# Where three pieces of a decoder layer stand: weight rounding on VectorE, powers ahead of gathers, feed-forward rows started inside attention

## The chip, the cores and the metric

One core of a Trainium2 chip runs the whole layer in one launch. The metric is device time in microseconds (us), less is better. The kernel before takes 332.67 us (median of 3 runs, 332.55 to 332.74). The engines are TensorE (PE; its weight loads are PEld), VectorE (DVE), ScalarE (ACT), GpSimd (POOL) and SyncE (SP, whose queue issues the plain DMAs). Each works through its own instructions in order and waits on semaphores that others raise.

## The reference

`x` is 16 x 128 x 256 in float32 and passes three blocks, each with a layer norm ahead and a residual behind:

```
x = x + moe(_layernorm(x))          # 8 experts, top 2, capacity 192, and a shared expert
x = x + cross_attention(_layernorm(x), ctx)   # 16 samples, latent 64
x = x + ffn(_layernorm(x))          # D_FF = 1024

_bitlinear(x, w):  xn = rmsnorm(x)
                   xq = round(xn * 127/max|xn|) / (127/max|xn|)      # by row
                   wq = clip(round(w * s), -1, 1) / s, s = 1/mean|w| # by tensor
                   y  = xq @ wq
ffn(x)   = bitlinear(silu(bitlinear(x, w1)) * bitlinear(x, w2), w3)
```

Attention projects the context and x to 64 latent rows, takes a softmax over 256 x 256 scores, applies it, normalises over each sample, and projects back.

## The kernel before, in words

All of it is one program with a hand-written order for each engine. A wait is `wait_ge(semaphore, count)`; `free(engine, semaphore, count)` is the same for a buffer or PSUM bank that must be released.

**Expert stage.** The tokens go in 7 groups of 512 rows: one group of the shared expert, three of gathered expert rows, three more of the shared one. A loop over n works on group n+1 (`ahead`), n (`here`), n-1 (`back`) and n-2 (`last`). Weights are made ternary in three passes: scale and add the magic number (rounding), subtract the magic number, clip. `round_weights(m)` (L749) is the first on VectorE; the gate and up weights of the eight experts (`wg_f`, in `raw_region`, jobs 2 to 5) get it instead on ScalarE (L1194), between `rows_transposed(0)` and group 0's Silu (L1205). VectorE's product with the Silu result is L901. GpSimd gathers the twelve tiles of expert rows (L509), then takes a power (reciprocal root) for each group (`square_root(n)`, L515; its input is L918, its first reader L868), six ahead of `gather(0)` and the seventh behind it. Each `gather(p)` issues four indirect DMAs (L521) that bring a pair's expert outputs back; it needs the outputs of all expert groups in memory. After `gather(1)` GpSimd raises `y_here`, on which VectorE's `add_expert_rows` (L959) waits.

**Attention.** Eight pairs of samples, p from -1 to 9, again with `ahead`, `here`, `back`, `last` = p+1, p, p-1, p-2. By TensorE's lines: theta L1542, phi L1548, g L1557, transposes of the probabilities L1569, scores L1580, the product with g L1590, the projection back L1598, sample statistics L1607. VectorE: reciprocal sums L1025, sample statistics L1035 to L1037, centring L1039, scaling L1050 (it waits for GpSimd's power L598), row statistics L1089 to L1096, x out L1113. ScalarE: softmax scaling L1304, relu L1323, Exp L1339.

**Feed-forward.** Eight pairs of tiles, `ffn_step(n)` on each engine. For a pair: `row_stats` (VectorE L966, L969), `centre_rows` (GpSimd L544 to L548), `row_absmax` (VectorE L973), `row_scales` (GpSimd L554 to L565; the rows are rounded in L559), `transpose_rows_of` (TensorE L1502), `rows_back` (ScalarE L1274), and for each of its two tiles `up` (TensorE L1479, 8 matmuls into four banks), `gate` (ScalarE, Silu, L1251), `hidden` (VectorE L980), `hidden_absmax` (L985), `squares` (ScalarE L1262), `hidden_scales` (GpSimd L571 to L582), `whole_hidden` (ScalarE L1257), transposes L1491, `down` L1510. Pairs 0 and 1 are begun by `ffn_behind(p)`:

```
return {NP - 2: (-2,), NP - 1: (-1,), NP: (0,)}.get(p, ())
...
if p == NP:                 # TensorE and ScalarE
    ffn_step(-1)
    ffn_step(0)
for n in range(1, NP + 2):
    ffn_step(n)
```

So step 0 of the feed-forward part stands as one block between attention steps 8 and 9 (pair 7's last pieces are in step 9), on all four engines.

Of the kernel before, what the change touches and what calls it, by code (L numbers as in the profile page):

```python
# [35 lines left out]
def decoder_layer(  # L36
# [21 lines left out]
    XG = ST // G  # L58
# [11 lines left out]
    with ExitStack() as stack:  # L70
# [224 lines left out]
        wr_done = sem("wr_done")  # L295
# [46 lines left out]
        def ffn_behind(p):  # L342

            return {NP - 2: (-2,), NP - 1: (-1,), NP: (0,)}.get(p, ())

# [18 lines left out]

        def flat(ap, names):
            return ap.rearrange(f"p {names} -> p ({names})")
# [12 lines left out]

        def rounded(m):  # L380

            return 1 if m == DOWN_JOB else m - DOWN_JOB + 1

# [85 lines left out]
        def _(pool):  # L469
# [56 lines left out]
            for n in range(FIRST + XG + 2):  # L526
                square_root(n)
# [4 lines left out]
            for n in range(FIRST + XG + 2, NGR):  # L532
                square_root(n)
# [59 lines left out]
            for p in range(-1, NP + 2):  # L593
                ahead, here, _back, last = pairs_at(p)
                if last is not None:
                    pool.wait_ge(a_tvar, last + 1)
                    t = tst[:, last % 2]
                    nc.gpsimd.tensor_tensor(t[:, 4:5], t[:, 3:4], minus_half[:, 0:1], ALU.pow).then_inc(a_trstd, 1)  # L598
                if here is not None:
# [14 lines left out]
                for n in ffn_behind(p):  # L614
                    ffn_step(n)
# [5 lines left out]
        def _(dve):  # L621
# [238 lines left out]
            ahead_up(0)  # L860

# [159 lines left out]
            for p in range(-1, NP + 2):  # L1021
# [20 lines left out]
                if ahead is not None:  # L1042
                    dve.wait_ge(y_here, ahead + 1)
                    add_expert_rows(ahead, 0)
                if last is not None:
# [46 lines left out]
                if back is not None:  # L1092
# [5 lines left out]
                    dve.sem_inc(a_st, 1)  # L1098
                if ahead is not None:
# [15 lines left out]
                for n in ffn_behind(p):  # L1115
                    ffn_step(n)
# [5 lines left out]
        def _(act):  # L1122
# [42 lines left out]
            def less_magic(m):  # L1165
# [4 lines left out]
                elif m in GATE_UP_JOBS:  # L1170
                    act.wait_ge(wr_done, 2 * (m - GATE_UP_JOBS[0]) + 2)
                else:
                    act.wait_ge(wm_done, rounded(m))
# [17 lines left out]
            act.wait_ge(winv_done, 2)  # L1191
            for e in range(E):
                gate_up = flat(wg_f[:, e], "k n")
                nc.scalar.activation(gate_up, gate_up, ACT.Identity, bias=magic[:, 0:1],  # L1194
                                     scale=winv[:, C_WG + e:C_WG + e + 1]).then_inc(wr_done, 1)
# [75 lines left out]
            def rows_back(n):  # L1271
                act.wait_ge(f_t1, n + 1)
                free(act, f_up, 4 * (n - 1))
                nc.scalar.activation(fqT[:, n % 2].rearrange("p q k t -> p (q k t)"),  # L1274
                                     bank[4][:, n % 2 * H:(n % 2 + 1) * H].bitcast(F16), ACT.Identity,
# [21 lines left out]
            for p in range(-1, NP + 2):  # L1297
                ahead, here, back, last = pairs_at(p)
                if back is not None:
                    act.wait_ge(a_rinv, back + 1)  # L1300
                    for b in range(2):
# [3 lines left out]
                        ins.then_inc(a_pn, 1)  # L1305
                if here is not None:
# [352 lines left out]
```

## Time and profile before

| what | value |
|---|---|
| median of 3 runs | 332.67 us |
| profiled execution, its own time | 332.65 us |
| its span, first to last instruction | 330.4 us |
| busy: PE, DVE, ACT, POOL | 195.6, 222.8, 229.4, 144.2 us |
| mean granted TensorE clock | 0.739 |
| statistics of one pair (L966, L969) | 0.94 us |
| absolute maximum of one pair's rows (L973) | 0.67 us |
| clip of 128x2048 (L755, late attention) | 0.61 to 0.69 us |
| centring on GpSimd (L544 to L548) | 2.1 us, the rows themselves 1.04 |
| power on GpSimd in attention (L598) | 0.55 us |
| group 0's four Silu (L1205) | 1.10 us |
| Silu table load (at the first L1251) | 1.28 us |

Busy time is that of an engine's own instructions; the rest of the span it waits. The granted clock is 1.00 at TensorE's 2.4 GHz and 0.50 at 1.2 GHz; a mean between them is a mix of the two. In the timeline rows below, a bracket says how long the engine stood idle just before the row and what released it; "x8" is eight instructions merged in one row, the second number is the time that they took together.

### The profile page before, as it was taken

How to read it: one execution, taken by the hardware profiler on the slowest of the kernel's cores; microseconds unless marked ns; L12 is line 12 of the kernel's file. 1: busy time of each engine (PE TensorE's matmuls, PEld its weight loads, DVE VectorE, ACT ScalarE, POOL GpSimd, SP SyncE). 2: the span in 40 equal slices, each digit the busy share in tenths (PEclk: the TensorE clock that was granted, in tenths of full speed). 3: DMA queues.
4: the chain of work that ended last, by engine and by line, in shares of the span. 5: the costliest groups of instructions: out<-in, count | busy, mean ns of one | idle time of the engine just before them, and what ended most of it. 6: DMA issues, size and time to landing. Idle time of an engine off the chain costs nothing. (4 is left out here: it accounts for less than half of the span.)

```text
span 330.4 us, 4210 instructions
## 1 busy us (share of the span) xinstructions
PE 195.6 (59%) x1099; PEld 116.8 (35%) x1106; DVE 222.8 (67%) x627; ACT 229.4 (69%) x499; POOL 144.2 (44%) x263
## 2 busy tenths in 40 slices
PE   0950540564564622698866973926456787777764
PEld 0220430343343411466543642513113444444443
DVE  4569627938889647547879898442748768787621
ACT  1578898698888823677967787433618879798971
POOL 5640276011001283866664523263073776767330
PEclk9995555556777855656998597657758989789957
DMA  6999684900051131335433500000000000000010
GB/s 190 348 346 313 171 226 117 380 5 0 6 168 64 64 95 34 105 86 96 64 73 69 83 2 1 0 1 0 2 0 0 33 18 32 33 19 32 16 49 32
DMA packets 24775, 27.87 MB, mean 84 GB/s; under 512 B 3888, under 2 KB 21808, under 8 KB 24752
## 3 DMA queue, kind: packets, MB, share of 16 engines
q1 hardware_dynamic: 22640, 21.81, 21.3%
q0 software_dynamic: 2112, 5.79, 9.1%
q8 instruction: 9, 0.15, 0.2%
q14 instruction: 14, 0.11, 0.1%
HBM read 21.79 MB, written 5.80 MB: 84 GB/s over the span
## 5 line engine op out<-in xcount | busy, mean ns | idle before, releaser
L1479 PE MATMUL bank<-row_region,work_region 128*128 128x512 bf16 x121 | 34.8, 434 | 6.6 <-DVE work_region L980 4.2
L1389 PE MATMUL bank<-ident,work_region 128*128 128x128 f32 x56 | 15.2, 447 | 38.1 <-ACT work_region L1135 38.1
L521 POOL DMA_INDIRECT raw_region<-expert_rows,tok_slot x32 | 31.2, 975 | 14.3 <-issue 8.1
L1251 ACT ACTIVATE work_region<-bank,work_region 128x512 f32<-128x512 f32 x32 | 21.9, 687 | 16.8 <-PE bank L1479 9.1
L980 DVE TENSOR_TENSOR work_region<-bank,work_region 128x512 f32<-128x512 f32 x32 | 22.0, 690 | 15.7 <-ACT work_region L1251 15.0
L515 POOL TENSOR_TENSOR m<-m,minus_half 128x4 f32<-128x4 f32 x7 | 8.0, 1149 | 49.0 <-DVE m L918 49.0
L1510 PE MATMUL bank<-row_region,work_region 128*128 128x256 bf16 x128 | 21.6, 325 | 8.4 <-DVE work_region L991 6.0
L1389 PEld LDWEIGHTS bank<-ident,work_region 128*128 128x128 f32 x56 | 8.0, 202 | 43.9 <-ACT work_region L1135 43.9
L1479 PEld LDWEIGHTS bank<-row_region,work_region 128*128 128x128 bf16 x128 | 13.1, 111 | 25.4 <-issue 14.5
L509 POOL DMA_INDIRECT work_region<-centred_rows,slot_tok x12 | 11.8, 980 | 21.6 <-DVE slot_tok L836 18.2
L1339 ACT ACTIVATE work_region<-bank,work_region 128x256 f32<-128x256 f32 x32 | 14.7, 472 | 8.8 <-DVE work_region L1083 8.8
L1257 ACT ACTIVATE work_region<-work_region,magic 128x1024 f32<-128x1024 f32 x16 | 19.6, 1230 | 1.2 <-POOL work_region L580 1.2
L985 DVE TENSOR_REDUCE work_region<-work_region 128x1 f32<-128x1024 f32 x16 | 19.5, 1216 | 0.3
L544 POOL TENSOR_TENSOR work_region<-x_sb,work_region 128x512 f32<-128x512 f32 x8 | 8.3, 1040 | 24.6 <-issue 19.8
L1510 PEld LDWEIGHTS bank<-row_region,work_region 128*128 128x128 bf16 x128 | 13.6, 112 | 14.4 <-DVE work_region L991 7.3
L998 DVE SCALAR_TENSOR_TENSOR work_region<-bank,work_region,x_sb 128x256 f32<-128x256 f32 x16 | 7.7, 481 | 14.6 <-PE bank L1510 14.6
L1304 ACT ACTIVATE work_region<-work_region 128x256 f32<-128x256 f32 x32 | 13.6, 500 | 5.0 <-DVE work_region L1025 5.0
L1135 ACT ACTIVATE work_region<-work_region,magic,m 128x256 f32<-128x256 f32 x28 | 14.6, 593 | 3.2 <-DVE m L724 3.2
L1262 ACT ACTIVATE work_region<-work_region 128x1024 bf16<-128x1024 f32 x16 | 16.7, 1046 | 0.0
L959 DVE SCALAR_TENSOR_TENSOR x_sb<-raw_region,tok_w,x_sb 128x256 f32<-128x256 f32 x32 | 16.4, 558 | 0.0
L1491 PE MATMUL bank<-ident_half,work_region 128*128 128x128 f16 x128 | 11.2, 237 | 8.7 <-ACT work_region L1257 8.7
L1212 ACT ACTIVATE work_region<-work_region,magic,m 128x128 f32<-128x128 f32 x28 | 11.5, 490 | 6.8 <-DVE m L886 6.8
(255 smaller groups left out, 611.6 us busy)
## 6 DMA issues: line engine op xcount, KB each, us to landing
digit_region<-in_L_ffn_w_dram SPq DMA_DIRECT2D x3, 1024.0 KB, 7.1
centred_rows<-row_region SPq DMA_DIRECT2D x1, 2080.0 KB, 15.6
x_sb<-in_x_dram SPq DMA_DIRECT2D x4, 512.0 KB, 7.6
digit_region<-in_x_by_feature_dram SPq DMA_DIRECT2D x4, 512.0 KB, 8.4
raw_region<-in_L_attn_Wg_dram SPq DMA_DIRECT2D x1, 2048.0 KB, 13.7
work_region<-in_ctx_dram SPq DMA_DIRECT2D x8, 256.0 KB, 2.7
out_dram<-work_region SPq DMA_DIRECT2D x16, 128.0 KB, 1.7
expert_rows<-raw_region SPq DMA_DIRECT2D x3, 512.0 KB, 3.2
```

What stands on the lines that cost most here:

```text
L521: nc.gpsimd.indirect_dma_start(yg[:, k, j, :], None, y_dram, bass.IndirectOffsetOnAxis(ap=tok_slot[:, k, j:j + 1], axis=0)).then_inc(yg_in ...
L959: nc.vector.scalar_tensor_tensor(out=x_sb[:, j, :], in0=yg[:, k, j, :], scalar=tok_w[:, k, j:j + 1], in1=x_sb[:, j, :], op0=ALU.mult, op1= ...
L980: nc.vector.tensor_tensor(fh[:, j % 4, i * HALF:(i + 1) * HALF], bank[2 * i + 1][:, :], fsg[:, i, :], ALU.mult).then_inc(f_h, 1)
L985: nc.vector.tensor_reduce(fu[:, j // 2 % 2, 1, j % 2:j % 2 + 1], fh[:, j % 4, :], AX.X, ALU.max, apply_absolute_value=True).then_inc(f_ama ...
L1135: nc.scalar.activation(qm[:, n % 2, t, :], xn[:, n % 2, t, :], ACT.Identity, bias=magic[:, 0:1], scale=m1[:, n % 2, 4, t:t + 1]).then_inc( ...
L1251: nc.scalar.activation(fsg[:, i, :], bank[2 * i][:, :], ACT.Silu, scale=fx[:, n % 2, 7, q:q + 1]).then_inc(f_sg, 1)
L1257: nc.scalar.activation(fh[:, j % 4, :], fh[:, j % 4, :], ACT.Identity, bias=magic[:, 2:3], scale=fu[:, j // 2 % 2, 8, j % 2:j % 2 + 1]).th ...
L1262: nc.scalar.activation(fsq[:, j % 2, :], fh[:, j % 4, :], ACT.Square, accum_out=fu[:, j // 2 % 2, 0, j % 2:j % 2 + 1]).then_inc(f_sq, 1)
L1339: nc.scalar.activation(p_sb[:, here % 2, b, c, :], bank[2 + b][:, c * H:(c + 1) * H], ACT.Exp, bias=nmax[:, b, c:c + 1], accum_out=rsum[:, ...
L1389: ins = nc.tensor.transpose(bank[4 + t // 2][:, c:c + P], qm[:, n % 2, t, k * P:(k + 1) * P], ident[:, :])
L1479: ins = nc.tensor.matmul(bank[2 * i + u][:, :], fqT[:, n % 2, q, k, :], up_q[u][:, k, i * HALF:(i + 1) * HALF], start=(k == 0), stop=(k == ...
L1510: ins = nc.tensor.matmul(bank[7][:, j % 2 * H:(j % 2 + 1) * H], fhT[:, j % 2, k * P:(k + 1) * P], down_q[:, k, :], start=(k == 0), stop=(k ...
```

## The change

Four edits.

1. ScalarE's eight passes over `wg_f` are gone; VectorE does `round_weights(m)` for jobs 2 to 5 behind `ahead_up(0)`, ahead of the loop over groups. `less_magic` waits on VectorE's counter for all.
2. GpSimd issues all seven `square_root(n)` ahead of `gather(0)`.
3. `ffn_behind`, `ffn_step(-2)`, `(-1)` and `(0)` are gone. Their pieces stand singly in attention steps 7, 8 and 9.
4. Transposed rows of pairs 0 and 1 go to PSUM banks 3 and 2 (the score banks; TensorE waits for step 7's last Exp) and no longer to bank 4, where pair 7's probabilities are transposed.

```diff
+        def rows_bank(n):
+            b = bank[3 - n] if n < 2 else bank[4]
+            return b[:, n % 2 * H:(n % 2 + 1) * H].bitcast(F16)
...
# GpSimd
-            for n in range(FIRST + XG + 2):
+            for n in range(NGR):
                 square_root(n)
...
             gather(0)
-            for n in range(FIRST + XG + 2, NGR):
-                square_root(n)
             gather(1)
...
# GpSimd, attention step p, behind the power of pair `last`
+                if p == NP:
+                    row_scales(1)
+                if p == NP + 1:
+                    centre_rows(2)
...
# GpSimd, end of the step
-                for n in ffn_behind(p):
-                    ffn_step(n)
+                if p == NP - 1:
+                    centre_rows(0)
+                    centre_rows(1)
+                    row_scales(0)
...
# VectorE
             ahead_up(0)
+            for m in GATE_UP_JOBS:
+                round_weights(m)
...
# VectorE, ahead of L1050
+                if p == NP - 1:
+                    row_stats(0)
+                    row_stats(1)
+                if p == NP + 1:
+                    hidden(1)
...
# VectorE, behind L1096
+                if p == NP - 1:
+                    row_absmax(0)
+                    row_absmax(1)
+                if p == NP + 1:
+                    hidden_absmax(1)
...
# VectorE, end of the step, behind L1113
-                for n in ffn_behind(p):
-                    ffn_step(n)
+                if p == NP:
+                    hidden(0)
+                    hidden_absmax(0)
+                if p == NP + 1:
+                    row_stats(2)
...
# ScalarE
-            act.wait_ge(winv_done, 2)
-            for e in range(E):
-                gate_up = flat(wg_f[:, e], "k n")
-                nc.scalar.activation(gate_up, gate_up, ACT.Identity, bias=magic[:, 0:1],
-                                     scale=winv[:, C_WG + e:C_WG + e + 1]).then_inc(wr_done, 1)
...
# ScalarE, step p, behind the softmax scaling
+                if p == NP:
+                    rows_back(0)
...
# ScalarE, end of the step: Silu's table by an instruction of one element
+                if p == NP - 1:
+                    nc.scalar.activation(tst_act[:, 1:2], magic[:, 0:1], ACT.Silu, scale=0.0).then_inc(act_chain, 1)
                 if p == NP:
-                    ffn_step(-1)
-                    ffn_step(0)
+                    rows_back(1)
+                    gate(0)
+                    gate(1)
+            squares(0)
+            squares(1)
...
# TensorE, in up(j)
+                    if j == 0 and i == 1:
+                        pe.wait_ge(f_qT, 2)
...
# TensorE, in transpose_rows_of(n)
-                free(pe, f_qT, n)
+                if n < 2:
+                    pe.wait_ge(a_exp, 4 * NP)
+                else:
+                    free(pe, f_qT, n)
...
# TensorE, step 8: ahead of L1569, behind it, behind L1598, behind L1607
+                if p == NP:
+                    transpose_rows_of(0)
...
+                if p == NP:
+                    transpose_rows_of(1)
...
+                if p == NP:
+                    pe.wait_ge(a_tvar, NP - 1)
+                    up(0)
...
                 if p == NP:
-                    pe.wait_ge(a_pTsb, 2 * NP)
-                    pe.wait_ge(a_tvar, NP - 1)
-                    ffn_step(-1)
-                    ffn_step(0)
+                    up(1)
```

The order of instructions at three places; a row is a line of the kernel, the operation, output from inputs by region, the size and a count. The changed kernel has line numbers of its own.

VectorE at the start of the expert stage, before (`m` holds a group's scales, `raw_region` the expert weights):

```order
L732 TENSOR_SCALAR m<-m,wmean 128x4
L738 TENSOR_TENSOR m<-m 128x4
L901 TENSOR_TENSOR work_region<-bank,work_region 128x512
L904 TENSOR_TENSOR work_region<-work_region,snd_b 128x512
L909 TENSOR_REDUCE m<-work_region 128x4
L749 TENSOR_SCALAR raw_region<-raw_region,winv 128x256 x8
L917 TENSOR_TENSOR m<-m 128x4
L918 TENSOR_SCALAR m<-m 128x4
```

and now:

```order
L731 TENSOR_SCALAR m<-m,wmean 128x4
L737 TENSOR_TENSOR m<-m 128x4
L748 TENSOR_SCALAR raw_region<-raw_region,winv 128x512 x8
L902 TENSOR_TENSOR work_region<-bank,work_region 128x512
L905 TENSOR_TENSOR work_region<-work_region,snd_b 128x512
L910 TENSOR_REDUCE m<-work_region 128x4
L748 TENSOR_SCALAR raw_region<-raw_region,winv 128x256 x8
L918 TENSOR_TENSOR m<-m 128x4
L919 TENSOR_SCALAR m<-m 128x4
```

Eight 128x512 passes have come in between group 0's scales (L738 before, L737 now) and its product with Silu (L901 before, L902 now).

GpSimd from the gathers of expert rows (L509, now L504) on, before:

```order
L509 DMA work_region<-centred_rows,slot_tok 128x260 x12
L515 TENSOR_TENSOR m<-m,minus_half 128x4 x6
L521 DMA raw_region<-expert_rows,tok_slot 128x256 x4
L515 TENSOR_TENSOR m<-m,minus_half 128x4
L521 DMA raw_region<-expert_rows,tok_slot 128x256 x4
L608 TENSOR_TENSOR work_region<-work_region,minus_half 128x2
```

and now:

```order
L504 DMA work_region<-centred_rows,slot_tok 128x260 x12
L510 TENSOR_TENSOR m<-m,minus_half 128x4 x7
L516 DMA raw_region<-expert_rows,tok_slot 128x256 x8
L605 TENSOR_TENSOR work_region<-work_region,minus_half 128x2
L516 DMA raw_region<-expert_rows,tok_slot 128x256 x4
```

The seventh power has left the place between the first two fours of gathers and stands ahead of all eight.

TensorE, attention steps 7 (its end), 8 and 9 and the start of feed-forward step 1, before (L1502 row transposes, L1479 up, L1569 transposes of probabilities, L1590 product with g, L1598 projection, L1607 statistics):

```order
L1598 MATMUL bank<-work_region,out_w 128x256 x2
L1607 MATMUL bank<-work_region 128x2
L1569 MATMUL bank<-ident,work_region 128x128 x8
L1590 MATMUL bank<-work_region 64x256 x4
L1598 MATMUL bank<-work_region,out_w 128x256 x2
L1607 MATMUL bank<-work_region 128x2
L1502 MATMUL bank<-ident_half,work_region 128x128 x4
L1479 MATMUL bank<-row_region,work_region 128x512 x16
L1502 MATMUL bank<-ident_half,work_region 128x128 x4
L1598 MATMUL bank<-work_region,out_w 128x256 x2
L1479 MATMUL bank<-row_region,work_region 128x512 x16
L1491 MATMUL bank<-ident_half,work_region 128x128 x8
```

and now (the same as L1520, L1494, L1589, L1612, L1620, L1632):

```order
L1620 MATMUL bank<-work_region,out_w 128x256 x2
L1632 MATMUL bank<-work_region 128x2
L1520 MATMUL bank<-ident_half,work_region 128x128 x4
L1589 MATMUL bank<-ident,work_region 128x128 x8
L1520 MATMUL bank<-ident_half,work_region 128x128 x4
L1612 MATMUL bank<-work_region 64x256 x4
L1620 MATMUL bank<-work_region,out_w 128x256 x2
L1494 MATMUL bank<-row_region,work_region 128x512 x8
L1632 MATMUL bank<-work_region 128x2
L1494 MATMUL bank<-row_region,work_region 128x512 x8
L1620 MATMUL bank<-work_region,out_w 128x256 x2
L1494 MATMUL bank<-row_region,work_region 128x512 x16
```

Both row transposes have moved ahead of pair 7's product with g, `up(0)` ahead of its statistics, and only `up(1)` and the projection are left before step 1.

## Rows read from the trace of the kernel before

**Rows 1.** Chain of waits, late attention: start us, us, what.
```profile
231.00 8.36 issue
239.36 1.04 POOL work_region L544
```

**Rows 2.** Timeline, first expert stage: start us, us, engine line, [idle before <-releaser].
```profile
44.92 5.73 ACT L1194 ACTIVATE raw_region<-raw_region,magic,winv 128x512 f32<-128x512 f32 x8
...
51.69 0.69 DVE L901 TENSOR_TENSOR work_region<-bank,work_region 128x512 f32<-128x512 f32 x1 [6.48 <-ACT work_region L1205]
...
52.82 1.11 POOL L509 DMA_INDIRECT work_region<-centred_rows,slot_tok  x1 [0.30 <-issue]
...
56.28 1.96 POOL L515 TENSOR_TENSOR m<-m,minus_half 128x4 f32<-128x4 f32 x1 [2.36 <-DVE m L918]
...
60.93 0.15 DVE L868 TENSOR_TENSOR m<-m 128x4 f32<-128x4 f32 x1
```

**Rows 3.** L749, its two sizes: duration ns min/median/max, first and last start.
```profile
L749 DVE TENSOR_SCALAR raw_region<-raw_region,winv x8: 343/347/348, 53.7 to 55.6; 128x256 f32<-128x256 f32 x8
L749 DVE TENSOR_SCALAR digit_region<-digit_region,winv x3: 1270/1890/1891, 174.0 to 195.9; 128x2048 f32<-128x2048 f32 x3
```

**Rows 4.** Timeline, end of the expert stage, GpSimd and VectorE.
```profile
114.16 1.04 POOL L521 DMA_INDIRECT raw_region<-expert_rows,tok_slot  x1 [4.27 <-DMA expert_rows<-raw_region]
...
115.28 0.17 DVE L918 TENSOR_SCALAR m<-m 128x4 f32<-128x4 f32 x1
...
118.97 1.05 POOL L515 TENSOR_TENSOR m<-m,minus_half 128x4 f32<-128x4 f32 x1
...
124.04 0.95 POOL L521 DMA_INDIRECT raw_region<-expert_rows,tok_slot  x1 [0.30 <-issue]
...
126.86 1.67 DVE L959 SCALAR_TENSOR_TENSOR x_sb<-raw_region,tok_w,x_sb 128x256 f32<-128x256 f32 x4
```

**Rows 5.** Timeline, attention step 7, VectorE and TensorE.
```profile
204.29 0.99 DVE L1036 TENSOR_TENSOR work_region<-work_region 128x1 f32<-128x1 f32 x1
...
205.63 1.94 PE L1557 MATMUL bank<-g_w,work_region 128*128 128x64 f32 x8 [1.47 <-DVE work_region L1037]
...
213.86 0.21 DVE L1096 SCALAR_TENSOR_TENSOR work_region<-work_region 128x1 f32<-128x1 f32 x1
```

**Rows 6.** Timeline, attention step 8, GpSimd, VectorE and TensorE.
```profile
216.37 0.20 POOL L554 TENSOR_TENSOR work_region<-work_region 128x2 f32<-128x2 f32 x1 [8.17 <-DVE work_region L973]
...
218.07 0.94 POOL L559 TENSOR_SCALAR work_region<-work_region 128x256 f32<-128x256 f32 x2
...
222.43 0.48 DVE L1050 SCALAR_TENSOR_TENSOR work_region<-bank,work_region 128x256 f32<-128x256 f32 x1 [4.30 <-POOL work_region L598]
...
223.06 1.98 PE L1590 MATMUL bank<-work_region 128*64 128x256 f32 x8 [2.80 <-DVE work_region L1050]
```

**Rows 7.** Page, costliest groups: count, then busy us, mean ns, idle before.
```profile
L1479 PE MATMUL bank<-row_region,work_region 128*128 128x512 bf16 x121 | 34.8, 434 | 6.6 <-DVE work_region L980 4.2
...
L1251 ACT ACTIVATE work_region<-bank,work_region 128x512 f32<-128x512 f32 x32 | 21.9, 687 | 16.8 <-PE bank L1479 9.1
...
L985 DVE TENSOR_REDUCE work_region<-work_region 128x1 f32<-128x1024 f32 x16 | 19.5, 1216 | 0.3
```

**Rows 8.** Timeline, step 9 and feed-forward step 1.
```profile
243.11 1.22 PE L1598 MATMUL bank<-work_region,out_w 64*128 64x256 f32 x4 [7.10 <-ACT work_region L1323]
...
245.18 0.67 DVE L973 TENSOR_REDUCE work_region<-work_region 128x2 f32<-128x512 f32 x1
...
246.96 0.69 DVE L980 TENSOR_TENSOR work_region<-bank,work_region 128x512 f32<-128x512 f32 x1 [1.11 <-ACT work_region L1251]
...
247.59 0.94 POOL L559 TENSOR_SCALAR work_region<-work_region 128x256 f32<-128x256 f32 x2
...
252.38 0.39 PE L1502 MATMUL bank<-ident_half,work_region 128*128 128x128 f16 x4
```

**Rows 9.** Stretch table: length, busy us of each engine, TensorE clock, DMA share, GB/s.
```profile
244.30:330.40 86.10, 61.86 (x388) 35.29 (x392) 56.84 (x94) 63.59 (x86) 46.06 (x135) 0.84 0.08 25
```

More of the change, by code:

```diff
@@ L294, in decoder_layer @@
         sw_round = sem("sw_round")
-        wr_done = sem("wr_done")
         xg_in = [sem(f"xg_in{g}") for g in range(XG)]
@@ L340, in ffn_pair @@
             return n if 0 <= n < NP else None
-        def ffn_behind(p):
-            return {NP - 2: (-2,), NP - 1: (-1,), NP: (0,)}.get(p, ())
         AW = 6 + 3 + 6
@@ L378, in decoder_layer @@
         GATE_UP_JOBS, DOWN_JOB = (2, 3, 4, 5), 6
-        def rounded(m):
-            return 1 if m == DOWN_JOB else m - DOWN_JOB + 1
         FFN_ABS_AT = {0: 0, 1: 1, 2: 2}
@@ L1169, in less_magic @@
                     act.wait_ge(sw_round, m + 1)
-                elif m in GATE_UP_JOBS:
-                    act.wait_ge(wr_done, 2 * (m - GATE_UP_JOBS[0]) + 2)
                 else:
-                    act.wait_ge(wm_done, rounded(m))
+                    act.wait_ge(wm_done, m - 1)
                 nc.scalar.activation(whole, raw, ACT.Identity, bias=magic[:, 1:2]).then_inc(wi_done, 1)
@@ L1273, in rows_back @@
                 free(act, f_up, 4 * (n - 1))
-                nc.scalar.activation(fqT[:, n % 2].rearrange("p q k t -> p (q k t)"),
-                                     bank[4][:, n % 2 * H:(n % 2 + 1) * H].bitcast(F16), ACT.Identity,
+                nc.scalar.activation(fqT[:, n % 2].rearrange("p q k t -> p (q k t)"), rows_bank(n), ACT.Identity,
                                      bias=magic[:, 3:4]).then_inc(f_qT, 1)
@@ L1496, in transpose_rows_of @@
                 pe.wait_ge(f_qm, 2 * n + 2)
-                free(pe, f_qT, n)
-                to = bank[4][:, n % 2 * H:(n % 2 + 1) * H].bitcast(F16)
+                if n < 2:
+                    pe.wait_ge(a_exp, 4 * NP)
+                else:
+                    free(pe, f_qT, n)
+                to = rows_bank(n)
                 for q in range(2):
```

## The prediction

> **What bounds the kernel now.** I read three views. First the chain of waits: late in attention it holds a piece of 8.36 us in which the engine waits for nothing that the profile shows, up to 239.36, where GpSimd begins to centre pair 2's rows [rows 1]. No engine is saturated there; each stage is a relay through four in-order queues, so what counts is the last wait of each stage. Then the rows of the first expert stage: ScalarE spends 44.92 to 50.65 on eight roundings (L1194), and VectorE idles 6.48 us before L901 at 51.69, that is from 45.21, because ScalarE's Silu is queued behind those roundings [rows 2]. Last, the rows from 203 us to the first full feed-forward step (244 us), where the third part of the change lies.
>
> **Part 1, rounding on VectorE.** Removed from ScalarE: eight 128x512 passes. Added on VectorE, at 45.21 where it idles: eight of the same size in tensor_scalar form. The trace has that form at 128x256 (348 ns at most) and at 128x2048 (1270 ns undisturbed) [rows 3]. A straight line between them gives 0.48 us for 128x512; back to back the next starts some 0.07 us before the end, so 0.41 us each and 3.3 us for eight. They end at 48.5. Silu now runs under them, so L901 starts at 48.4 to 48.5 in place of 51.69: **-3.3 us**. Everything behind it in the stage (squares, the four subtractions of the magic number, rounding of the down weights, group 1's rows) keeps its order and moves along. Bounds: if the pass has no fast mode, the nearest row is L980's 0.69 us for 512 elements with one PSUM input [rows 8]: 8 x 0.69 = 5.5, L901 at 50.7, -1.0. If it cost nothing, Silu (1.1 us) would set it and the gain would be 5.3, but no row is below 348 ns for half the size, so -3.4 is the end.
>
> What else hangs on these passes: GpSimd is issuing its twelve gathers until 53.93 (L509 at 52.82, 1.11 long) and its first power is queued behind them. That power ran from 56.28 for 1.96 us and its result was first used at 60.93 (L868), now wanted at 57.6 [rows 2]. Undisturbed gathers leave it free at 53.9, so it ends by 55.9: no cost.
> If the passes kept GpSimd from working for their 3.3 us, the gathers would end at 57.2, the power at 58.2 to 59.2, and 0.6 to 1.6 us of the gain would go. The one row where both meet speaks against most of it: the last gather overlaps the down weights' passes and took 1.11 us against 0.95 for one that meets nothing, and the passes' durations spread over only 343 to 348 ns [rows 2 to 4].
> The Trainium skill (SBUF — State Buffer, "SBUF: two separate sides") has such a rule: a VectorE instruction in a 2-port mode holds the port pair it shares with GpSimd for its whole length, and a DMA issued by GpSimd cannot write its descriptors meanwhile. By that rule the sum would be some 1.1 us smaller; by the overlapping rows it stays.
>
> **Part 2, the seventh power ahead of the gathers.** Its input is ready at 115.45 (L918) but GpSimd runs four gathers from 114.16, so it starts at 118.97 [rows 4]. Now it starts at 115.5, and VectorE and ScalarE finish the last shared groups up to 3 us earlier. But all eight gathers now stand behind it. Before, eight gathers and the power took 114.16 to 124.99; now the power ends at 116.6, the gathers start at 116.7 and, at their pitch of 1.25 us, end at 126.5. The token that lets VectorE add expert rows follows the eighth gather. VectorE began that at 126.86, set by its own work; now it is ready at 123.9 and waits for the token until 126.6. Gain **-0.2 us** (bounds 0 and -0.5); the other 3 us turn into that wait.
>
> **Part 3, pairs 0 and 1 made ready inside attention steps 7, 8, 9.** Three places.
> Step 7. Statistics of pair 0 (0.94 us) leave the end of step 6, and GpSimd's centring no longer runs against VectorE's L1036 (0.99 us for one element per partition). TensorE waited 1.47 us for that value before L1557 at 205.63 [rows 5]. Now it is there before L1548 ends: -1.47 us up to L1096, which ends at 212.6 and not 214.07. The four statistics now in the step (1.9 us) lie under TensorE's transposes and scores.
> Step 8. TensorE's L1590 of pair 7 ran at 223.06, released by L1050 (VectorE had idled 4.30 us for GpSimd's power), because that power stood behind row scales and centring from 216.37 on [rows 6]. New order on GpSimd: scales of pair 0, power, scales of pair 1. After 212.6: absolute maximum 0.67; row scales until both rows are rounded 2.64 (216.37 to 219.01) and 0.55 more to their end; the weights' clip, which now runs beside them, may hold them 0.6; power 0.6; scales of pair 1 to rounded rows 2.64; total with the small gaps 220.5. TensorE has pair 1's transposes (0.6) ahead of L1590, which starts at 221.1: -2.0 in all so far. The power is no longer last; the rounding of pair 1's rows is. The Silu table load falls into ScalarE's idle time before step 8.
> Steps 8 and 9. Before, 20.05 us pass from L1590 to L1598 at 243.11 [rows 6, 8], since all of feed-forward step 0 lies between. New path: L1590 and L1598 3.1; up(0) eight matmuls of 434 ns (L1479's mean) 3.4; last Silu half 0.69 and product 0.69; absolute maximum 1.2; pair 7's statistics and centring 0.95; hidden(1)'s two halves 1.7; L1050 0.4; relu 0.5 [rows 6 to 8]. Sum 12.6, hence L1598 at 233.8: -9.3. up(1) runs under the absolute maximum.
> Given back at the first full step: L973 of pair 2 (245.18 before) has to wait for xout, new statistics 0.9 and GpSimd's centring 1.04, about 238.0, so it moves only -7.2. The 1.11 us that VectorE idled behind it, before L980 at 246.96, is no longer waited, so the products move **-8.2**. GpSimd's rows for pair 2 were rounded at 248.53 and used at 252.38 (L1502) [rows 8]; now GpSimd begins that chain at 236.9 in place of 239.36 and delivers at 245.0, against 244.1 wanted. The 3.9 us of cover are used up; ScalarE's own queue reaches the copy of these rows at 245.7, so it costs at most 0.4. With up(1) at the higher TensorE clock 0.3 comes back, with both ups 2 us. I take **-8.5** (bounds -7.8 and -10.2).
>
> **Sum**, against the profiled execution's own 332.65 us (span 330.4 and 2.25 around it; the median of the runs is 332.67): -3.3 - 0.2 - 8.5 = -12.0, so **320.6 us**. The steady feed-forward steps and the tail keep their work.
>
> **Rivals.**
> 1. The port: the passes hold the gathers. Price 1.1, 321.7 us. For: the first power took 1.96 us where the seventh took 1.05, with a VectorE pass beside it. Against: the 1.11 us row. Chance 0.10.
> 2. GpSimd paces the feed-forward steps, so that only its own start counts: 239.36 to 236.9, less one pair of queue places, about -3 for part 3: 332.65 - 3.3 - 0.2 - 3.0 = 326.1 us. For: its cover of 3.9 us is gone. Against: it is busy 46 of 86 us there [rows 9]. Chance 0.13.
> 3. Part 3 gives nothing: what is put into the queues ahead of pair 7 (transposes 0.6, up(0) and up(1) 6.8, VectorE's 4) delays pair 7 by as much as step 0 did; only parts 1 and 2 are left, 329.1 us. Against: most of the 20.05 us were idle. Chance 0.06.
> 4. Slower: the new spacing keeps TensorE at its lower level (1.2 GHz, 0.50 in the rows) through the feed-forward stage. It is busy 61.86 of 86.10 us at a granted 0.84 [rows 9]; at 0.50 that is 103.9, so the stage would be 17.8 longer and the kernel 338.4 us. It decides once the stage's clock is under 61.86 x 0.84 / 98.1 = 0.53. Nothing in the rows takes work from TensorE in this stage. Chance 0.03.
> 5. It does not do what it says: none of the three places moves, 332.6 us. Chance 0.01.
>
> **How the numbers follow.** The forecast has 0.67, the rest (a wait that I have not seen, most likely between cases 1 and 3) 0.10. 0.2% (0.7 us) is about what a measurement of this kernel can tell from no change. Faster 0.96, within 0.2% 0.01, slower 0.03. Range: the forecast's own terms run from -3.4 - 0.5 - 10.2 = -14.1 (318.6) to -1.0 - 0 - 7.8 = -8.8 (323.9). Every later matmul may meet another clock level; eight of L1479 at the mean take 3.5 us and with another level less, so I allow 2 us below, 316.6, and reach above to rival 2, 326.1.
>
> **What the profile after would show.** Part 1: L901's successor near 48.5 with VectorE busy ahead of it. Part 2: the power at once after its input, and a wait for the token before the first expert rows. Part 3: no 1.47 us wait in step 7; L1590 of pair 7 released by the rounding of pair 1's rows; some 12.6 us from it to the last L1598; rows of pair 2 rounded barely in time. I would be wrong if the first passes take over 0.5 us each, if TensorE waits between L1502 and L1590 for more than 1 us, or if the full steps themselves become longer.

## The result, and the profile after

The changed kernel takes 314.15 us (median of 4 runs, 313.40 to 316.18) against 332.61 us for the kernel before on the same chip: ratio 0.951, 95% interval 0.946 to 0.956, so 16.3 us less (14.7 to 17.8). The two medians alone would say 18.5 us, because the kernel before runs from 328.1 to 333.1 us and its first three executions, from one of which the forecast started, lie at the long end. By the ratio, 314.15 us stand for a kernel before of 330.3 us; its medians in the three later sets are 331.09, 330.30 and 330.47. Forecast were 12.0 less, 320.6 us, range 316.6 to 326.1. The sign was right; the time lies below the range.

The profiled execution took 313.4 us with a span of 311.5 us, where before had 330.4 us. PE is busy 193.8 us, DVE 225.4, ACT 224.5, POOL 145.3; the mean granted TensorE clock is 0.752. Nearly the same work fits into less time: waits have gone.

**Part 1.** Timeline of the changed kernel, first expert stage, VectorE and then GpSimd (start us, us, engine line, idle before), against [rows 2]:

```profile
44.64 3.25 DVE L748 TENSOR_SCALAR raw_region<-raw_region,winv 128x512 f32<-128x512 f32 x8
47.80 0.68 DVE L902 TENSOR_TENSOR work_region<-bank,work_region 128x512 f32<-128x512 f32 x1
...
49.85 2.54 DVE L748 TENSOR_SCALAR raw_region<-raw_region,winv 128x256 f32<-128x256 f32 x8
...
57.69 0.15 DVE L869 TENSOR_TENSOR m<-m 128x4 f32<-128x4 f32 x1
```

```profile
43.79 1.03 POOL L504 DMA_INDIRECT work_region<-centred_rows,slot_tok  x1 [0.30 <-issue]
45.12 1.30 POOL L504 DMA_INDIRECT work_region<-centred_rows,slot_tok  x1 [0.31 <-issue]
46.73 1.28 POOL L504 DMA_INDIRECT work_region<-centred_rows,slot_tok  x1 [0.30 <-issue]
48.31 0.95 POOL L504 DMA_INDIRECT work_region<-centred_rows,slot_tok  x1 [0.31 <-issue]
...
53.32 1.60 POOL L504 DMA_INDIRECT work_region<-centred_rows,slot_tok  x1 [0.30 <-issue]
54.95 1.05 POOL L510 TENSOR_TENSOR m<-m,minus_half 128x4 f32<-128x4 f32 x1
```

The eight passes take 3.25 us and are followed at once by L902, which is the L901 that stood at 51.69: 3.9 us earlier, of which 0.48 was there already before any changed instruction (L737 starts at 44.56, its L738 of before at 45.04). The two gathers that ran beside the passes took 1.30 and 1.28 us in place of 0.95. VectorE paid a little as well: the eight 128x256 passes behind them took 2.54 us, and before

```profile
53.74 2.18 DVE L749 TENSOR_SCALAR raw_region<-raw_region,winv 128x256 f32<-128x256 f32 x8
```

The last of the twelve gathers took 1.60 us (1.11 before). The power behind it still ended at 56.00; its result is first used at 57.69, 3.2 us earlier than before, and that row waited for nothing.

**Part 2.** The same kernel at the end of the expert stage, GpSimd and then VectorE, against [rows 4]:

```profile
111.82 1.01 POOL L510 TENSOR_TENSOR m<-m,minus_half 128x4 f32<-128x4 f32 x1 [5.03 <-DVE m L919]
112.99 1.04 POOL L516 DMA_INDIRECT raw_region<-expert_rows,tok_slot  x1 [0.17 <-issue]
...
120.59 0.96 POOL L516 DMA_INDIRECT raw_region<-expert_rows,tok_slot  x1 [0.30 <-issue]
121.85 0.94 POOL L516 DMA_INDIRECT raw_region<-expert_rows,tok_slot  x1 [0.30 <-issue]
```

```profile
120.24 1.67 DVE L960 SCALAR_TENSOR_TENSOR x_sb<-raw_region,tok_w,x_sb 128x256 f32<-128x256 f32 x4
...
124.66 1.67 DVE L960 SCALAR_TENSOR_TENSOR x_sb<-raw_region,tok_w,x_sb 128x256 f32<-128x256 f32 x4 [0.59 <-POOLq L608]
```

The forecast wanted VectorE to wait for a token behind the eighth gather. VectorE starts at 120.24 with no wait in front of it, while the seventh gather has not begun and the eighth ends at 122.79. Only the second pair's rows wait, 0.59 us.

**Part 3.** The same kernel from attention step 7 to the first full feed-forward step: TensorE, then VectorE, against [rows 5, 6, 8]:

```profile
199.23 1.08 PE L1575 MATMUL bank<-g_w,work_region 128*128 128x64 f32 x8 [0.19 <-DVE work_region L1038]
...
212.53 0.61 PE L1520 MATMUL bank<-ident_half,work_region 128*128 128x128 f16 x4 [1.47 <-POOL work_region L552]
213.07 1.98 PE L1612 MATMUL bank<-work_region 128*64 128x256 f32 x8
...
216.14 3.14 PE L1494 MATMUL bank<-row_region,work_region 128*128 128x512 bf16 x8
...
224.91 0.70 PE L1620 MATMUL bank<-work_region,out_w 64*128 64x256 f32 x4 [3.10 <-ACT work_region L1331]
...
235.67 0.57 PE L1520 MATMUL bank<-ident_half,work_region 128*128 128x128 f16 x4 [0.80 <-POOL work_region L552]
```

```profile
204.30 0.21 DVE L1102 SCALAR_TENSOR_TENSOR work_region<-work_region 128x1 f32<-128x1 f32 x1
...
228.63 0.69 DVE L974 TENSOR_REDUCE work_region<-work_region 128x2 f32<-128x512 f32 x1 [1.15 <-POOL work_region L537]
229.24 1.31 DVE L981 TENSOR_TENSOR work_region<-bank,work_region 128x512 f32<-128x512 f32 x2
```

L1575 (before: L1557) waits 0.19 us and not 1.47. L1612 (L1590) comes right behind the transposes of pair 1's rows, which had waited for GpSimd's rounding, as forecast. From it to the last L1620 (L1598) pass 11.84 us (20.05 before, 12.6 forecast). TensorE waits 0.80 us for pair 2's rows, where the forecast had let this cost 0.4 at most.

### The profile page after: what moved, and what is told of

Same layout as the page of the kernel before. It is cut to its first block, busy times and chain, and to the rows that moved or that the text cites. A ratio compares the mean times of both kernels' runs of the same rounds, so it can differ in the third digit from the quotient of the medians.

```text
span 311.5 us, 4220 instructions
## 1 busy us (share of the span) xinstructions
PE 193.8 (62%) x1106; PEld 114.5 (37%) x1106; DVE 225.4 (72%) x635; ACT 224.5 (72%) x492; POOL 145.3 (47%) x263
## 4 chain that ended last, share of the span: by engine, by line
POOL 19%; DVE 18%; PE 18%; issue 15%; ACT 12%; SPq 10%; DMA 6%; POOLq 0%; DVEq 0%; ACTq 0%
POOL raw_region L516 5%; SPq L416 5%; PE bank L1494 4%; DMA x_sb<-in_x_dram 3%; SPq L417 3%; ACT work_region L1149 2%; PE bank L1528 2%; PE bank L1402 2%; DVE work_region L981 2%; ACT work_region L1219 2%; PE bank L1575 2%; ACT work_region L1258 2%; POOL work_region L552 2%; ACT work_region L1227 2%; DVE m L719 1%
## 5 line engine op out<-in xcount | busy, mean ns | idle before, releaser
L1494 PE MATMUL bank<-row_region,work_region 128*128 128x512 bf16 x128 | 37.7, 445 | 3.2 <-DVE work_region L981 3.1
L510 POOL TENSOR_TENSOR m<-m,minus_half 128x4 f32<-128x4 f32 x7 | 7.1, 1013 | 50.8 <-DVE m L919 50.8
L1528 PE MATMUL bank<-row_region,work_region 128*128 128x256 bf16 x128 | 20.0, 309 | 6.9 <-DVE work_region L992 4.5
L504 POOL DMA_INDIRECT work_region<-centred_rows,slot_tok x12 | 13.0, 1086 | 21.1 <-DVE slot_tok L835 17.8
L1494 PEld LDWEIGHTS bank<-row_region,work_region 128*128 128x128 bf16 x128 | 13.2, 112 | 23.8 <-issue 14.1
L1347 ACT ACTIVATE work_region<-bank,work_region 128x256 f32<-128x256 f32 x32 | 14.7, 472 | 7.5 <-DVE work_region L1089 7.5
L1269 ACT ACTIVATE work_region<-work_region 128x1024 bf16<-128x1024 f32 x16 | 16.7, 1043 | 0.0
L1506 PE MATMUL bank<-ident_half,work_region 128*128 128x128 f16 x128 | 10.3, 226 | 9.8 <-ACT work_region L1264 9.8
L1326 ACT ACTIVATE work_region<-bank 128x512 f32<-128x512 f32 x16 | 9.2, 595 | 7.2 <-PE bank L1589 7.2
```

The source lines that it names most:

```text
L1269: nc.scalar.activation(fsq[:, j % 2, :], fh[:, j % 4, :], ACT.Square, accum_out=fu[:, j // 2 % 2, 0, j % 2:j % 2 + 1]).then_inc(f_sq, 1)
L1494: ins = nc.tensor.matmul(bank[2 * i + u][:, :], fqT[:, n % 2, q, k, :], up_q[u][:, k, i * HALF:(i + 1) * HALF], start=(k == 0), stop=(k == ...
L1528: ins = nc.tensor.matmul(bank[7][:, j % 2 * H:(j % 2 + 1) * H], fhT[:, j % 2, k * P:(k + 1) * P], down_q[:, k, :], start=(k == 0), stop=(k ...
```

## The experiments

Each ran in five rounds beside the kernel before. A kernel's own line numbers differ by a few; its rows are named by before's or after's line in brackets. First the three parts, each alone in the kernel before.

**Part 1 alone**: `for m in GATE_UP_JOBS: round_weights(m)` behind VectorE's `ahead_up(0)`, ScalarE's eight passes gone.

> The kernel before with the first part alone: the eight 128x512 roundings of the gate and up weights on VectorE instead of ScalarE. The forecast's own term says 3.3 us less (8 x 0.41), so a ratio of about 0.990. The changed kernel's trace showed its first L902 3.9 us earlier, of which about 0.45 us was already there before any changed instruction, so 3.4 us: the same number. If VectorE's passes held back the gathers in a way that costs later, the gain would be 2 us or less. If the whole excess over the forecast came from this part, the gain would be 7 us or more.

Ratio 0.992 (0.988 to 0.996), 2.7 us less (1.5 to 4.0). Its L903 (L901) starts at 47.87, and the first expert rows at 123.42 in place of 126.86 [rows 4]: 3.4 us, or 3.0 without the 0.42 us by which this run was ahead before any changed instruction (its L738 at 44.62 and not 45.04). The interval holds the forecast's 3.3.

**Part 2 alone**:

```
-            for n in range(FIRST + XG + 2):
+            for n in range(NGR):
                 square_root(n)
...
             gather(0)
-            for n in range(FIRST + XG + 2, NGR):
-                square_root(n)
             gather(1)
```

> The kernel before with the second part alone: all seven powers ahead of the first gather. Theory of the forecast: 0.2 us less, since VectorE would still wait for the eighth gather. Rival, from the changed kernel's trace: the first L960 there came at 120.24 while the second pair's gathers were still being issued, so the token comes with the first pair's gathers alone; then the first L960 here starts about 3 us earlier than 126.86, and 1 to 3 us of it reach the end.

Ratio 0.991 (0.988 to 0.995), 3.0 us less (1.8 to 4.1): as much as part 1, and not the forecast 0.2. Timeline of this kernel, GpSimd and then VectorE (L957 is L959 of before):

```profile
123.17 0.95 POOL L521 DMA_INDIRECT raw_region<-expert_rows,tok_slot  x1 [0.30 <-issue]
124.42 0.95 POOL L521 DMA_INDIRECT raw_region<-expert_rows,tok_slot  x1 [0.30 <-issue]
125.68 0.95 POOL L521 DMA_INDIRECT raw_region<-expert_rows,tok_slot  x1 [0.30 <-issue]
```

```profile
124.08 1.67 DVE L957 SCALAR_TENSOR_TENSOR x_sb<-raw_region,tok_w,x_sb 128x256 f32<-128x256 f32 x4
...
128.69 1.67 DVE L957 SCALAR_TENSOR_TENSOR x_sb<-raw_region,tok_w,x_sb 128x256 f32<-128x256 f32 x4 [0.78 <-POOLq L609]
```

The gathers' times are those forecast (the last ends at 126.63). The step from them to the token is what failed: VectorE starts at 124.08, 2.8 us earlier than before and 2.5 ahead of that end.

**Part 3 alone** (the changed kernel with parts 1 and 2 taken back).

> The kernel before with the third part alone: the feed-forward rows of two pairs piece by piece in steps 7 to 9. The forecast's term: 8.5 us less (7.8 to 10.2). From the two traces read together: 3.4 us in step 7 and 8 stood at a higher granted clock of TensorE in the changed kernel, so if that clock belongs to this part, the gain is 12 to 14 us and the scores of step 7 (L1575) take about 1.1 us here too; if the clock belongs to the first part or to chance, they take about 1.9 us and the gain is 8 to 10 us.

Ratio 0.968 (0.963 to 0.972), 10.8 us less (9.2 to 12.4). The g matmuls of step 7 (its L1583; the expectation calls them scores) took 1.97 us, the half clock, which by the expectation went with 8 to 10 us; 10.8 lies between its two branches, and the interval touches both. The three parts give 2.7 + 3.0 + 10.8 = 16.5 us, against 16.3 for the changed kernel, and 14.7 when it ran again (below). They add up within what the runs can tell; an interaction of up to some 3 us is not excluded.

**The statistics put back** to the end of step 6, in the changed kernel:

```
                 if p == NP - 1:
-                    row_stats(0)
                     row_stats(1)
...
+                if p == NP - 2:
+                    row_stats(0)
                 if p == NP:
                     hidden(0)
```

> The changed kernel with one piece put back: VectorE's statistics of the first pair's rows stand at the end of step 6 again, as before the change, and no longer at the start of step 7. Theory A: the 1.47 us wait of TensorE in step 7 comes back, and with it the half clock of step 7 and 8, so this kernel takes 3 to 5 us more than the changed one. Theory B: the wait comes back alone and the clock stays where it is, 1 to 1.6 us more. Theory C: the clock level there has nothing to do with that wait, and the statistics' move was worth nothing: within 0.5 us of the changed kernel.

Ratio 0.954 (0.949 to 0.959). To place it, the changed kernel ran again.

> The changed kernel itself, unaltered, as the yardstick for the three edits that run beside it and for the run with the statistics put back: it should give its ratio of 0.951 again. If it comes out at 0.954, then the 1.5 us by which the run with the statistics put back was longer is mostly the difference between two days, and theory C holds there.

Ratio 0.956 (0.949 to 0.962), 14.7 us less (12.7 to 16.7). So the statistics' return costs nothing that the medians can tell, though its profiled span is 1.5 us longer (314.1 and 312.6). Theory A falls with its price of 3 to 5 us, although its condition, the whole wait, was not met; between B and C it stays open. TensorE in step 7 of the run with the statistics put back, and its VectorE row of L1037 (L1036 of before):

```profile
199.33 1.09 PE L1576 MATMUL bank<-g_w,work_region 128*128 128x64 f32 x4 [0.65 <-DVE work_region L1038]
```

```profile
198.83 0.16 DVE L1037 TENSOR_TENSOR work_region<-work_region 128x1 f32<-128x1 f32 x1
```

The wait is 0.65 us and not 1.47. What is missing, 0.8 us, is the VectorE operation on one element that took 0.99 us in before [rows 5] and takes 0.16 here: GpSimd's centring, which ran against it, is not back. In before it stood here:

```profile
204.23 1.04 POOL L544 TENSOR_TENSOR work_region<-x_sb,work_region 128x512 f32<-128x512 f32 x1 [4.00 <-DVE work_region L969]
```

VectorE's L1036 started at 204.29, 0.06 us behind it, and ended 0.01 us behind its end. It took 0.99, with the same two offsets, in both other kernels that centre there (parts 1 and 2 alone). By the Trainium skill (SBUF — State Buffer, "SBUF: two separate sides"), VectorE and GpSimd share a port pair, and whichever starts first holds it for its whole instruction when VectorE reads two SBUF inputs against a GpSimd operation that reads SBUF. These rows agree: the 0.8 us come and go with the centring.

The same program also shows how far TensorE's clock moves between executions. First row from the changed kernel run again, to be read against 199.23 above:

```profile
197.90 1.97 PE L1575 MATMUL bank<-g_w,work_region 128*128 128x64 f32 x8
```

One program, and step 7 is at half clock here and at full clock there. Step 7 (from one start of L1102 to the next) took 10.10 us in the one and 7.64 in the other, yet L1102 of pair 7 starts at 205.22 and 204.30: most was made up for in earlier steps. So "3.4 us of clock in step 7", which I read out of the first two traces, is no gain of the change.

The profile with the statistics put back says more than its median. From the first expert rows to L1102 of pair 7 it took 86.5 us, as long as in the three kernels with the old order there (85.5 to 87.0), while the changed kernel's two profiles took 84.1 and 84.4; TensorE ran its step 7 at the half clock from the g matmuls to the product with g (1.83 us for its L1613, 1.08 and 1.09 for L1612 in the other two). In the next stretch, to pair 7's L1620, it got 0.9 to 1.0 us back (19.72 against 20.61 and 20.72). One profile does not settle whether the statistics' place does this.

**What the late rows cost.** Three edits on the changed kernel. The first moves `transpose_rows_of(1)` on TensorE:

```
-                if p == NP:
-                    transpose_rows_of(1)
...
                     ins.then_inc(a_tx, 1)
+                if p == NP:
+                    transpose_rows_of(1)
```

> The changed kernel with TensorE's transposes of pair 1's rows behind L1612 of pair 7. In the changed kernel's trace L1612 starts at 213.07, right behind those transposes, which waited 1.47 us for GpSimd's rounding, while ScalarE's copy, the other thing it needs, ended at 211.7. If the rounding of pair 1's rows is the last wait of step 8, as the forecast said, L1612 starts 1.3 us earlier and the end comes 1 to 1.3 us earlier. Rival: the transposes, now between L1612 and the output projection, hold up the feed-forward matmuls by as much, and the time is the same.

Ratio 0.953 (0.946 to 0.959), 0.6 us under the changed kernel run beside it, so not told apart from it. Locally it does more than expected: L1610 (L1612) starts 1.9 us earlier than in that run, so the rounding of pair 1's rows was the last wait of step 8, and pair 7's L1620 starts at 223.23 against 225.94. The second group of pair 2's up matmuls then is the place where it is lost; first the run beside it, then this one (matmuls, and the stretch of 12 us: length, busy us of PE, PEld, DVE, ACT, POOL, TensorE clock, DMA share, GB/s):

```profile
231.09 1.89 PE L1494 MATMUL bank<-row_region,work_region 128*128 128x512 bf16 x8 [0.95 <-DVE work_region L981]
...
226.00:238.00 12.00, 7.95 (x37) 3.46 (x38) 9.69 (x19) 8.73 (x14) 7.68 (x22) 0.81 0.00 0
```

```profile
228.91 3.57 PE L1494 MATMUL bank<-row_region,work_region 128*128 128x512 bf16 x8 [0.93 <-DVE work_region L981]
...
223.50:235.50 12.00, 8.90 (x32) 2.99 (x32) 8.23 (x15) 6.80 (x12) 7.38 (x21) 0.61 0.00 0
```

Eight matmuls at the half level take 3.57 us instead of 1.89: a lead of 2.2 us ahead of them, 0.5 behind. From L1620 to the end TensorE is granted 0.80 in place of 0.88, and the span is 0.5 us longer than the other's (313.1 and 312.6). Whether the edit brings the lower clock on or only met it stays open: the two profiles of all three edits together (below) hold it too and were granted 0.84 over that stretch, the changed kernel's two, part 3 alone and the next run 0.88 without it; but the two last kernels, which hold it as well, got 0.90, and the run with the statistics put back 0.85 without it.

**Pair 2's rows earlier**: `row_stats(2)` ahead of `hidden(0)` on VectorE, `centre_rows(2)` behind `row_scales(1)` on GpSimd, both at p == NP instead of NP + 1.

> The changed kernel with pair 2's statistics (VectorE) and centring (GpSimd) made at the end of step 8 and no longer at the end of step 9. GpSimd idled 9.5 us there. If, as the forecast said, pair 2's rows set the start of the full feed-forward steps (VectorE waited 1.15 us for the centring at 228.63 and TensorE 0.80 us for the rounded rows at 235.67), the waits go and the end comes 1 to 2.5 us earlier. Rival: VectorE's 1 us of statistics ahead of the first product delays the path to pair 7's L1620 by up to 1 us, since VectorE waits there only 0.21 and 1.69 us, and the net is nothing.

Ratio 0.944 (0.937 to 0.950), 2.8 us under the changed kernel beside it; its highest run (313.38 us) lies below that kernel's lowest (313.92). Its rows, TensorE's transposes of pair 2's rows and VectorE's absolute maximum:

```profile
234.77 0.39 PE L1518 MATMUL bank<-ident_half,work_region 128*128 128x128 f16 x4
```

```profile
227.90 0.68 DVE L973 TENSOR_REDUCE work_region<-work_region 128x2 f32<-128x512 f32 x1
```

Neither waits any more (0.80 and 1.15 us above), and the maximum comes 1.8 us earlier (229.66 in the run beside it) though pair 7's L1618 (L1620) did not move (225.83). From that L1618 to the end pass 85.4 us (86.7 in the run beside it), so the profiles show 1.3 of the 2.8 us. The start of the full steps does pass to the end, as the forecast's third term assumed.

**All three**, the third on ScalarE, ahead of pair 7's relu:

```
                     gate(1)
-            squares(0)
+                    squares(0)
             squares(1)
```

> Both edits, and ScalarE's first squares of the hidden rows ahead of pair 7's relu instead of behind it (ScalarE idled 1.90 us before that relu). If the three are waits in series, the sum: 2.5 to 4 us less than the changed kernel. Rival: GpSimd's and VectorE's own work in the feed-forward steps paces them, so that what starts earlier waits in the first full step; then 1 us or less.

> The kernel of the run with all three edits, unaltered, as the yardstick for the next edit and to see how far its ratio of 0.9434 repeats. If the gain over the changed kernel is real it gives 0.940 to 0.947.

Ratios 0.943 (0.938 to 0.949) and 0.947 (0.943 to 0.952): 3.8 us under the changed kernel in the first set, and the second time at the edge of what it was to give. Against pair 2's rows earlier alone (312.84 us) the three edits are 1.0 us lower, which the runs do not tell apart, so the first and the third edit are not shown to be worth anything. Two more edits on top. The first, on TensorE in `up` and on VectorE at p == NP (`mix_stats` is the matmul that stood behind `up(0)`, `less_mean` the four operations on its result); the second moves `hidden(1)` behind the normalization.

```
                     if j == 0 and i == 1:
+                        mix_stats(NP - 1)
                         pe.wait_ge(f_qT, 2)
...
                     row_stats(2)
+                    less_mean(NP - 1)
                     hidden(0)
```

> The three edits, and one more: the small matmul that mixes pair 7's statistics stands between the halves of up(0) instead of behind up(0), and VectorE's four operations on them (0.9 us) stand at the end of step 8, where it idled 1.69 us before its first product, instead of behind hidden(0). If the last attention step is the path, pair 7's L1620 comes 0.5 to 1 us earlier and so does the end. Rival: hidden(1) still stands ahead of the step that lets relu begin, so nothing moves.

> As the last one, and hidden(1) (two products, 1.3 us) behind VectorE's normalization of pair 7 instead of ahead of it. The chain to pair 7's L1620 is then 1.5 to 2.3 us shorter than with the three edits alone, and the second pair's feed-forward matmuls start as much earlier. If the start of the full feed-forward steps is what sets the end, it comes 1 to 2 us earlier; if VectorE's queue (11 us of work in 14 us there) has become the path, 0.5 us or less.

Ratios 0.941 (0.937 to 0.945) and 0.944 (0.940 to 0.948), beside 0.947 for the three edits in the same set. Rows of the first, TensorE and then VectorE (L1026 is L1038 of after):

```profile
217.41 0.35 PE L1492 MATMUL bank<-work_region 128*128 128x2 f32 x2
...
224.76 0.70 PE L1631 MATMUL bank<-work_region,out_w 64*128 64x256 f32 x4 [2.34 <-ACT work_region L1332]
```

```profile
218.47 0.92 DVE L1026 SCALAR_TENSOR_TENSOR work_region<-work_region 128x1 f32<-128x1 f32 x1
```

The mixing comes at 217.41, but L1631 (L1620) at 224.76, later than 223.67 with the three edits alone, and in the second kernel at 224.71: the attention part got no shorter, against both expectations. In the first, VectorE is full there (from 216.38 to 230 no gap over 0.3 us), and one of its small operations runs against GpSimd again (0.92 us). In the second, VectorE's scaling (its L1055, L1050 of before) does come earlier, at 222.33 where the first kernel has it at 223.78, but relu (L1332) stands in ScalarE's queue behind the squares that the third edit put ahead of it:

```profile
222.33 0.47 DVE L1055 SCALAR_TENSOR_TENSOR work_region<-bank,work_region 128x256 f32<-128x256 f32 x1
...
223.22 1.05 ACT L1270 ACTIVATE work_region<-work_region 128x1024 bf16<-128x1024 f32 x1
...
224.26 0.40 ACT L1332 ACTIVATE work_region<-work_region 128x256 f32<-128x256 f32 x1
```

From there to the end the two kernels took 83.6 and 84.0 us at a granted 0.90, the three edits 86.0 at 0.84. The intervals of 0.947 and 0.941 overlap, so it stays open whether these edits are worth anything. The kernel with the first of them has the lowest ratio of all that ran (median 311.29 us; the second's is 311.28), and its interval lies below both of the changed kernel's.

## Why the forecast missed, step by step

A table of what each step was to give and gave, in us. Part 3 is split at three places: from the first expert rows to L1102 of pair 7 (L1096), from there to the last L1620 (L1598), and from there to the end. Its measured values are means over three profiles of each kind: the attention part unchanged (before, parts 1 and 2 alone: 86.5, 29.9, 86.0) and changed (part 3 alone, the changed kernel twice: 84.1, 20.8, 86.7).

| step | forecast | measured |
|---|---|---|
| part 1 | -3.3 | -2.7 (-4.0 to -1.5); in the trace -3.4 at L903, -3.0 at the first expert rows |
| part 2 | -0.2 (0 to -0.5) | -3.0 (-4.1 to -1.8) |
| part 3 | -8.5 (-7.8 to -10.2) | -10.8 (-12.4 to -9.2) |
| up to L1102 of pair 7 | -1.5 | -2.3 |
| to the last L1620 | -7.8 | -9.1 |
| from there on, given back | +0.8 | +0.7 |

**Part 2 is the step that failed**, and with 2.8 us it is the largest error in a term of the change. "The token that lets VectorE add expert rows follows the eighth gather" is true of the order in which the code is written: `gather(0)`, `gather(1)`, a wait for the first pair's data, the token. The rows show that GpSimd's queue gave the token while three gathers had yet to finish on the engine. By the code, what holds the token is then only the landing of the first pair's rows; the runs show no more than that it was there by 124.08, since VectorE did not wait for it. I had put "the other 3 us" into a wait that no row of before showed, and gave it bounds of half a microsecond. The gain is the idle time in this row of before's VectorE, behind the power of [rows 4]. With the power ahead of the gathers it is gone, and 2.8 of its 3.04 us are still there at the first expert rows:

```profile
120.06 0.16 DVE L868 TENSOR_TENSOR m<-m 128x4 f32<-128x4 f32 x1 [3.04 <-POOL m L515]
```

VectorE did wait 0.78 us for the second pair's token; the gain measured at the end, 3.0 us (1.8 to 4.1), does not tell whether that cost anything.

**Part 3, right in mechanism and 2.3 us too small.** The wait in step 7 fell from 1.47 to 0.19. L1612 behind the rounding of pair 1's rows, the late rows of pair 2 and the amount given back came as forecast. Mis-sized are two terms. The path from L1590 to the last L1598: 12.6 forecast, 11.84, 11.91 and 11.96 measured; the two products of `hidden(1)` ran back to back in 1.28 us, with their Silu already done, where I had 1.7. And it was set against 20.05 us before, the shortest of the three profiles with the old order (21.92 and 20.23 in the other two). The rest is the stretch up to L1102, 2.3 us shorter where the wait gave 1.3. The mean granted clock over it is 0.74 in the three old ones and 0.74, 0.70 and 0.76 in the new ones, so the clock's mean does not explain it; this 1.0 us stays open. The six other profiles with the new order took 84.1 to 85.9 us, which makes the mean of nine 84.5 and the open rest 0.7.

**Part 1, right within its interval.** The passes took 0.41 us each, as from the two neighbouring sizes. Of the rivals, that of the port showed in small: two gathers were held up by 0.35 us each and the eight 128x256 passes took 0.36 us longer, and the power's result was still there ahead of its reader. The row that the prediction set against this rival (1.11 us, [rows 2]) says little, for that gather and the passes overlap by 0.19 us only (53.74 to 53.93); rivals 2 and 3, with less gain, are out by the 10.8 us of part 3 alone, and TensorE was granted 0.88 in the feed-forward stage, not 0.50.

**The start of the sum.** The forecast took its 12.0 us off 332.65 us, one execution at the long end of the kernel before. By the ratio the level was 330.3, so some 2 of the 6.5 us between 320.6 and 314.15 come from there and not from the change. Neither this nor part 2 alone would have put the time outside the range, which begins at 316.6: less the 2.8 us of part 2 the forecast would have been 317.8.

The chances do not add up either: the forecast, the rest and the five rivals give 1.10, and the 0.96 for faster comes out only with one of the two 0.10 left out. The 0.10 for cases that I had not seen was placed between rivals 1 and 3, above the forecast. The error lay on the other side: no bound of mine allowed that an assumed new wait would not come.

## What to carry to other kernels

- Before writing a gain off against a new wait, find out which event ends that wait. An instruction that raises a semaphore and stands behind others in the code need not be behind their ends in time: here GpSimd's token came 2.5 us or more ahead of the end of the last gather in front of it, and that cost the forecast 2.8 of its 4.3 us.
- When a duration before is one profile's, ask how much it varies: here the same stretch of the same order took 20.05 to 21.92 us, and step 7 of one program 7.64 and 10.10.
- Work for a later stage goes into the idle time of the earlier one a piece at a time, and the piece that arrives last still sets the start: pair 2's statistics and centring, moved one step earlier, took another 2.8 us off the median, 1.3 of them seen in the profiles.

## What the runs showed of the hardware that I had not expected

- With part 2 alone, GpSimd's queue gave a semaphore at or before 124.08 us, while the rows of three indirect gathers that stand ahead of it in the queue ended at 124.12, 125.37 and 126.63. In the changed kernel it was there by 120.24, ahead of the starts of the seventh and eighth gather (120.59 and 121.85).
- VectorE operations on one element per partition took 0.99 and 0.92 us beside a GpSimd operation on 128x512, ending within 0.02 us of its end, and 0.16 without it. Beside VectorE's passes a gather took 1.30 us and not 0.95. By the Trainium skill (SBUF — State Buffer, "SBUF: two separate sides"), such passes could have kept GpSimd from writing descriptors for all their 3.25 us; the trace shows 0.35 us per gather, less than one such pass (0.41).
- One program's attention step 7 took 7.64 us at the full clock and 10.10 us mostly at the half clock, with 0.9 us between the two executions at its end.
